# Gates moved to the first tile's slot, second-half outputs and reloads issued from ScalarE, first-half finishing started with chunk 0

**Profile.** One profiled execution on the slowest core, in us unless ns is written; L12 is line 12 of the kernel. 1 busy time (PEld: TensorE's weight loads), 2 busy tenths in 40 slices (PEclk: granted clock), 3 DMA queues, 4 the chain that ended last, 5 costly groups with the idle time before them and its releaser, 6 DMA issues.

```text
span 3337.4 us, 56955 instructions; the slowest of 8 cores (3322.4 to 3337.4 us)
## 1 busy us (share of the span) xinstructions
PE 3244.2 (97%) x19984; PEld 1702.0 (51%) x19984; DVE 1539.3 (46%) x4293; ACT 974.4 (29%) x1754; POOL 82.5 (2%) x161
## 2 busy tenths in 40 slices
PE   4899999999999999999999999999999999999998
PEld 3765555555555555544444444444644445544443
DVE  5856666666666666631101135301264412324345
ACT  2546666666665666620001010101200001100002
POOL 1000000000000000000000000000000000000000
PEclk8999999999999999999999999999999999999999
DMA  9928556556555655674232575732456423138996
GB/s 162 158 33 112 99 91 114 91 91 103 91 91 96 107 99 99 138 237 137 89 101 89 135 234 152 190 104 85 165 150 177 142 90 115 55 127 275 312 305 232
DMA packets 132036, 456.68 MB, mean 137 GB/s; under 512 B 15152, under 2 KB 58800, under 8 KB 113328
## 3 DMA queue, kind: packets, MB, share of 16 engines
q1 hardware_dynamic: 115296, 307.59, 28.4%
q0 software_dynamic: 16464, 145.44, 28.2%
HBM read 506.14 MB, written 159.38 MB: 199 GB/s over the span
## 4 chain that ended last, share of the span: by engine, by line
PE 91%; DMA 3%; DVE 3%; DVEq 1%; issue 1%; another core or an unknown queue 0%; SPq 0%; ACT 0%; POOL 0%; ACTq 0%; POOLq 0%
PE pb L607 26%; PE pb L551 26%; PE pb L746 24%; PE pb L658 5%; PE pb L642 3%; DVE stx L946 2%; DMA BIG<-xin 1%; PE pb L668 1%; PE pb L636 1%; PE pb L638 1%; PE pb L728 1%; PE pb L755 1%; DMA XREG<-s_y 1%; PE pb L684 1%; PE pb L591 1%
## 5 line engine op out<-in xcount | busy, mean ns | idle before, releaser
L551 PE MATMUL pb<-BIG,WREG 128*128 128x512 bf16 x4096 | 1049.6, 379 | 5.0 <-DMA WREG<-wq 5.0
L746 PE MATMUL pb<-WREG,BIG 128*128 128x512 bf16 x4096 | 908.1, 380 | 3.5 <-DMA WREG<-s_w 3.5
L607 PE MATMUL pb<-WREG,BIG 128*128 128x512 bf16 x4096 | 885.3, 379 | 0.0
L746 PEld LDWEIGHTS pb<-WREG,BIG 128*128 128x128 bf16 x4096 | 401.1, 98 | 487.1 <-issue 7.5
L607 PEld LDWEIGHTS pb<-WREG,BIG 128*128 128x128 bf16 x4096 | 400.4, 98 | 481.5
L551 PEld LDWEIGHTS pb<-BIG,WREG 128*128 128x128 bf16 x4096 | 379.8, 97 | 320.5 <-issue 7.4
L850 ACT ACTIVATE WREG<-pb 128x512 bf16<-128x512 f32 x704 | 415.7, 599 | 281.5 <-PE pb L642 229.2
L1117 DVE BATCH_NORM_STATS2 XREG<-XREG 128x6 f32<-128x512 bf16 x128 | 88.5, 694 | 694.7 <-ACT XREG L885 694.4
L860 ACT COPY XREG<-pb 128x387 f32<-128x387 f32 x512 | 246.6, 482 | 141.7 <-PE pb L658 140.2
L885 ACT CAST XREG<-pb 128x512 bf16<-128x512 f32 x128 | 75.0, 586 | 719.1 <-PE pb L607 718.3
L658 PEld LDWEIGHTS pb<-XREG,WREG 128*128 128x128 bf16 x3072 | 219.1, 98 | 113.8 <-issue 4.3
(11 more groups left out here) (107 smaller groups left out, 1993.0 us busy)
## 6 DMA issues: line engine op xcount, KB each, us to landing
WREG<-s_w SPq DMA_DIRECT2D x296, 512.0 KB, 4.4
WREG<-wq POOLq DMA_DIRECT2D x32, 1024.0 KB, 12.5
s_w<-wo POOLq DMA_DIRECT2D x32, 1024.0 KB, 22.6
s_w<-wb POOLq DMA_DIRECT2D x32, 1024.0 KB, 22.3
y<-XREG SPq DMA_DIRECT2D x64, 512.0 KB, 6.9
BIG<-xin POOLq DMA_DIRECT2D x20, 1024.0 KB, 67.0
s_at<-WREG SPq DMA_DIRECT2D x128, 128.0 KB, 5.6
BIG<-s_at SPq DMA_DIRECT2D x16, 1024.0 KB, 16.1
```

Source lines behind the costliest of these rows:

```text
L551: mm = pe.matmul(bank[:], lhs[:, kt * 128:kt * 128 + 128], BT[:, x0:x0 + 4, kt * 128:kt * 128 + 128], start=(kt == 0), stop=(kt == KT - 1))
L607: mm = pe.matmul(pb[tt][:], RR[:, g, 4 * pc + k, 128 * tt:128 * tt + 128], WP[pc][:, 512 * k:512 * k + 512], start=(pc == 0 and k == 0), s ...
L746: mm = pe.matmul(pb[bank][:], RR[:, 1, 4 * pc + k, 128 * tt:128 * tt + 128], WP[pc][:, 512 * k:512 * k + 512], start=(pc == 0 and k == 0), ...
```

**Timings so far.**

| | before |
|---|---|
| runs, us | 3332.9, 3781.97, 3929.88 (median 3781.97) |
| profiled execution, us | 3339.2 |
| its span on the slowest core, us | 3337.4 |
| TensorE busy, us | 3244.2 (97%) |
| VectorE, ScalarE busy, us | 1539.3 (46%), 974.4 (29%) |
| mean granted TensorE clock of the cores | 0.990 to 0.994 |

**Reference program.**

```python
x = x + layernorm(attn(layernorm(x)))   # 32 heads of 128, one shared K and V, rope,
                                        # sliding window of 512, sigmoid weights, then @ Wo.T
x = x + layernorm(ffn(layernorm(x)))

def ffn(x):
    base = x @ W_base.T + b_base                      # 4096 x 4096
    gate = softmax(x @ W_gate.T)                      # 8 experts
    thr  = sigmoid(x @ W_thr + b_thr) * 0.125
    w = relu(gate - thr); w = w / (sum(w) or 1)
    h = einsum('nd,erd->ner', x, A_w)                 # rank 16
    return base + einsum('ner,ne,eor->no', h, w, B_w) * 2.0
```

**Modification.** The gate tiles HA, HWB and GZ to GI move from XREG to the slot of tile 0 in BIG; ScalarE's wait for the staging stores ahead of the first gate copy goes, and the reload of tile 0's `s_a` row is issued later, in pass 0. The reloads (`fin_load`, `tail_load`) and the outputs of the first half, with the outputs of tiles 8 to 11, are issued by ScalarE and no longer by SyncE between its weight loads. VectorE finishes two tiles after each of passes 8, 9 and 10 and one after 11 and 12 (before: two after 9 and 10, one after 11 to 14), and waits once, after pass 8, for all staging stores.

```diff
--- before.py
+++ after.py
@@ -309,13 +309,13 @@
         B2 = [XREG[:, 20768 + 512 * i:21280 + 512 * i] for i in range(2)]
         HWT = XREG[:, 21792:22816]
         ST8 = XREG[:, 22816:23584].bitcast(F32).rearrange("p (t s) -> p t s", t=8)
-        HA = XREG[:, 0:2192].bitcast(F32).rearrange("p (t s) -> p t s", t=8)
-        HWB = XREG[:, 2192:3216]
-        GZ = XREG[:, 3216:3344].bitcast(F32).rearrange("p (t e) -> p t e", t=8)
-        GM = XREG[:, 3344:3360].bitcast(F32)
-        GT = XREG[:, 3360:3376].bitcast(F32)
-        GS = XREG[:, 3376:3392].bitcast(F32)
-        GI = XREG[:, 3392:3408].bitcast(F32)
+        HA = BIG[:, 0:2192].bitcast(F32).rearrange("p (t s) -> p t s", t=8)
+        HWB = BIG[:, 2192:3216]
+        GZ = BIG[:, 3216:3344].bitcast(F32).rearrange("p (t e) -> p t e", t=8)
+        GM = BIG[:, 3344:3360].bitcast(F32)
+        GT = BIG[:, 3360:3376].bitcast(F32)
+        GS = BIG[:, 3376:3392].bitcast(F32)
+        GI = BIG[:, 3392:3408].bitcast(F32)
         OS = ([XREG[:, 16384 + 2048 * i:18432 + 2048 * i].bitcast(F32) for i in range(2)]
               + [XREG[:, 2048 * i:2048 * i + 2048].bitcast(F32) for i in range(2)])
 
@@ -417,38 +417,18 @@
             for g in range(2):
                 if g == 0:
                     sp.wait_ge(t2_pe, 32)
-                    for tt in range(8):
+                    for tt in range(1, 8):
                         a_load(1, tt)
                 for p, (pg, c, tiles, banks) in enumerate(F_PASS):
                     if pg != g:
                         continue
-                    if p == 8:
-                        for b in range(2):
-                            sp.wait_ge(y_st[b], 16 * 8)
-                        sp.wait_ge(yn_dv, 16)
-                        fin_load(sp, 0)
                     for pc in range(8):
+                        if p == 0 and pc == 4:
+                            sp.wait_ge(t3_pe, 1)
+                            a_load(1, 0)
                         if pc == 4 and g == 0 and 1 <= c <= 4:
                             y_store(8 + 2 * c - 2)
                             y_store(8 + 2 * c - 1)
-                        if p in (10, 11) and pc in (1, 5):
-                            k = 2 * (p - 10) + pc // 5
-                            out_stores(sp, k)
-                            fin_load(sp, k + 1)
-                        if 12 <= p <= 15 and pc == 2:
-                            out_stores(sp, p - 8)
-                            if p < 15:
-                                fin_load(sp, p - 7)
-                            else:
-                                tail_load(sp, 0)
-                                tail_load(sp, 1)
-                        if F_SETB <= p < F_SETB + 4 and pc == 2:
-                            tt = p - F_SETB
-                            out_stores(sp, 8 + tt)
-                            sp.wait_ge(fin_dv, 8 + tt + 1)
-                            if tt < 2:
-                                tail_load(sp, tt + 2)
-                            sp.dma_start(out=BT[:, tt, :], in_=s_y.ap()[12 + tt]).then_inc(yb_ld[tt], 16)
                         if p < F_LAST:
                             w_load(128 + 8 * p + pc + 8)
                     if g == 0:
@@ -911,10 +891,6 @@
                         for grp in range(4):
                             if TURN_COPY[g, tt + 1, grp] == "ac":
                                 turn_copy(g, tt + 1, grp)
-                    if tt == 0:
-                        for st in range(8):
-                            ac.wait_ge(a_st[st], 16 * 8 * (2 + g))
-                        ac.wait_ge(bs_dv, 64 * (2 + g))
                     gate_copy(g, tt)
                     if tt == 4:
                         gate_exp(g, 0)
@@ -924,9 +900,23 @@
                     for c in range(4):
                         y_sqrt(8 + 2 * c)
                         y_sqrt(8 + 2 * c + 1)
+            for b in range(2):
+                ac.wait_ge(y_st[b], 16 * 8)
+            ac.wait_ge(yn_dv, 16)
+            for k in range(8):
+                fin_load(ac, k)
+                out_stores(ac, k)
+            tail_load(ac, 0)
+            tail_load(ac, 1)
             ac.wait_ge(mv_dv, 4)
             mv4 = mv8[:, 0:8].rearrange("p (t k) -> p t k", t=4)
             ac.activation(sd8[:, 0:4], mv4[:, :, 1:2].squeeze(2), AF.Sqrt, bias=eps_sb[:]).then_inc(sd_ac, 1)
+            for tt in range(4):
+                out_stores(ac, 8 + tt)
+                ac.wait_ge(fin_dv, 8 + tt + 1)
+                if tt < 2:
+                    tail_load(ac, tt + 2)
+                ac.dma_start(out=BT[:, tt, :], in_=s_y.ap()[12 + tt]).then_inc(yb_ld[tt], 16)
             for tt in range(4, 8):
                 ac.wait_ge(mv_dv, 1 + tt)
                 ac.activation(sd8[:, tt:tt + 1], mv8[:, 2 * tt + 1:2 * tt + 2], AF.Sqrt,
@@ -1225,7 +1215,7 @@
                     for j, tt in enumerate(tiles):
                         dst = AST[tt] if g == 0 else BT[:, tt, 512 * c:512 * c + 512]
                         v.wait_ge(f_pe, F_FIRST[p] + j + 1)
-                        if g == 0 and c >= 1:
+                        if g == 0:
                             v.wait_ge(a_st[tt], 16 * (16 + c))
                         v.tensor_tensor(dst, pb[banks[j]][:], BB[:, 512 * c:512 * c + 512],
                                         op=OP.add).then_inc(f_dv, 1)
@@ -1245,11 +1235,14 @@
                     if g == 0 and c < 4:
                         norm_tile(8 + 2 * c)
                         norm_tile(8 + 2 * c + 1)
-                    if p in (9, 10):
-                        finish_tile(2 * (p - 9))
-                        finish_tile(2 * (p - 9) + 1)
-                    if 11 <= p <= 14:
-                        finish_tile(p - 7)
+                    if p == 8:
+                        for tt in range(8):
+                            v.wait_ge(a_st[tt], 16 * 24)
+                    if 8 <= p <= 10:
+                        finish_tile(2 * (p - 8))
+                        finish_tile(2 * (p - 8) + 1)
+                    if 11 <= p <= 12:
+                        finish_tile(p - 5)
                     if p == F_SETB - 1:
                         v.drain()
                         for tt in range(4):
```

**Estimate beforehand.** TensorE, busy 3244.2 of 3337.4 us, was taken to bound the kernel. Waits of 5.6 + 3.5 = 9.1 us at most, about 8 kept, off about 3336 gave 3328 us, range 3316 to 3341.

**Outcome.** Run time stayed within half a per cent, down by 0.43%.

The changed kernel took 3322.49 us (median of 8 runs, 3321.37 to 3717.53). In some executions of either kernel the cores of one die or of both show a lower granted clock and the time is longer; the long ones among these runs (here that of 3717.53 us) are left out of the comparisons. Against the kernel before, the ratio is 0.9957, 95% interval 0.9948 to 0.9966. The four runs of the kernel before that remain lie at 3332.9 to 3337.71 us, about 3336 with the profiled one, so the change is worth 0.0043 x 3336 = 14.3 us. In the profiled execution the slowest core spans 3320.3 us where it was 3337.4.

A forecast was written before the change was run, and what follows sets the result against it.

The forecast's parts named there:

- 5.6 + 3.5 = 9.1 us at most: TensorE's waits for ScalarE's copies (5.6 us) and for a weight load (3.5 us), claimed as the most winnable; about 8 kept.
- the wait for weights: Second weight stage: TensorE waits 3.5 us for a load SyncE issued late, behind finishing loads; claimed to go.
- the wait at the turn: Turn to second half: transposes wait for ScalarE's copies, held until staging stores landed; 5.6 us claimed, the stores' wait going.
- a copy chain of about 1 us: Turn to the second half: ScalarE's copy ahead of the transposes, claimed to remain, so about 8 of 9.1 us kept.
- half passes that carry less: Second weight stage: finishing begun one pass earlier lightens the half passes; no size of its own given.
- the danger: Reloads and outputs share DMA engines with weights: 3.5 us late in five passes, 3345 us or more; no separate chance.

**Why the prediction was right in place and too small in size.**

It said that TensorE bounds the kernel and that the change can only win back time in which TensorE stands still. The first half held. The second was the step that failed: "5.6 + 3.5 = 9.1 us at most" counted the waits by their length and put what follows a wait at nothing, without a reason, and the forecast kept 8 us of it (3328 us). Measured were 14.3 us (3322.49 us, ratio 0.9957), and 14.7 us in the slowest core's trace, from the first turning transpose to the last matmul of the last stage. The time lies inside the range of 3316 to 3341 us, but that range also holds the 3336 us of the kernel before, so this says little for the sum. TensorE was not only still but slow after standing: behind the wait of 3.79 us at the turn 32 transposes took 3.57 us instead of 1.95, and the clock was granted at 0.50 in the 5 us there; around the wait for weights it was 0.64 and 0.68 in two stretches of 5 us. That is the 14.7 - 9.1 = 5.6 us that the sum lacks, nearly all of it low clock (on the two cores whose clock stayed at 1.00 the same remainder is 0.4 and 0.5 us), and it had been in the trace of before. With ten spare matmuls filling part of the wait at the turn, its cause left as it was, the transposes behind it took 1.97 us and the clock stayed at 1.00 on all cores. The Trainium skill's page "TensorE: Matmul & The Clock Gate" (section "What's actually happening") says that the default state is throttled and activity releases the throttle; the trace agrees: the clock was 1.00 ahead of the wait of 3.79 us, 0.50 in the 5 us behind it, and 0.96 in the next 5 us, with TensorE busy again.

It said that a copy chain of about 1 us would remain at the turn. None did: in the changed kernel no transpose waits for ScalarE on any core, and from the first transpose to the last of the second half every core took 516.2 or 516.3 us (before 520.5 to 524.9).

It said that the wait for weights came from SyncE standing at a finishing tile before it issued the loads. That held. With the gates moved and outputs and reloads still issued by SyncE, one pass earlier, the wait was there on all cores (2.8 to 4.7 us; ratio 0.9972). With ScalarE issuing them but SyncE made to stand at the same semaphores, it was there on seven of eight (1.3 to 6.5 us), though SyncE then stood longer (57.0 to 72.6 us over the cores) than in the kernel before (26.6 to 37.8 us). With ScalarE issuing and no standing, the wait of the half passes was gone on all cores. The Trainium skill's page "DMA: Bandwidth & Descriptors" (section "Anatomy of one DMA — SWDGE (gpsimd) path") says, in a section on transfers that GpSimd issues, that DMA engines don't wait on semaphores and that any such wait happens on the issuing sequencer before dispatch; for SyncE the trace agrees: on the slowest core it spent 34.8 us on VectorE between 2858 and 3200 us before, and none after.

It also said that half passes that carry less would help, and named the danger that reloads and outputs, no longer in line with the weights, make these late. Both are seen when VectorE's old finishing order is put back and ScalarE still issues. Ahead of the last pass the DMA share was then 0.91 to 1.01 and weight pieces, issued in time, took 10.3 to 16.0 us to land, against 0.71 to 0.81 and 5.4 to 6.7 us in the changed kernel. TensorE waited 0.7 to 2.5 us for them on six of eight cores. So the danger is real, and the earlier finishing keeps it away. What it is worth in time is small and not resolved: without it the kernel still gained 12.7 of 14.3 us, and the intervals of the two overlap. In the changed kernel the danger did not come: from 3030 to 3120 us weight pieces landed in 9.6 us where they had taken 15.8 us.

The main cause of the outcome: two waits of TensorE, 5.6 us at the two turns (gates laid over staging tiles whose stores had to land) and 3.5 us for weights (their issuer stood at another engine's semaphore), together 9.1 us on the slowest core, and 5.6 us of low clock behind them. With the gates moved alone the kernel gained only 5 us (ratio 0.9985), although the stretch up to the last transpose was 4.0 to 8.6 us shorter on each core, since the wait for weights was then up to 10.9 us. SyncE stood longer at VectorE's finishing in that run (up to 45.0 us for 37.8); why it did stays open, as nothing was tried on it.

**What to carry to other kernels.**

Price a wait of TensorE by the time until its matmuls are back at their usual length, not by the idle time: compare the mean length of one group before and behind the wait, and look at the granted clock of short stretches. Loads that feed the critical engine should be issued by an engine that waits for nothing but their own buffer; a wait for an output in the same program holds back every load behind it. Moving the outputs to another engine doesn't take their traffic away, so see that it ends before the loads need the DMA engines: here that took the earlier finishing. When one wait is taken away, look for the next one in the same run: here part of a gain went into a wait that another part of the change removed.

**What the runs showed of the hardware that was not expected.**

Whether the clock fell was not the same for like waits. In the kernel before, the longest wait at the turn was 2.2 us on core 0 and 3.1 us on core 5, and their transposes kept 219 ns; on the six others it was 2.9 to 4.0 us and some transposes took 311 to 314 ns. A wait of 2.9 us (core 6) lost the clock and one of 3.1 us (core 5) did not. The waits for weights show the same in size: on the four cores where this wait was 0.4 to 2.0 us, the stretch from the last transpose to the last matmul was longer than after the change by that wait, within 0.2 us; on the four where it was 3.5 to 5.3 us, by 1.7 to 2.7 us more than the wait. The spread of the second weight stage over the cores, 946.4 to 956.4 us before, came from this and from the wait for weights, and closed to 942.6 to 942.9 us when both waits were gone.
